# Five routed tiles fetched ahead, ranks and sends moved up, scores at the segment's end

## The edit

Four things are changed together.

- `xg` gets six buffers in place of three and `ry` four in place of two. GpSimd fetches five tiles before it waits for the stores of `h` (`h_out`), and from then on stays five tiles ahead instead of two.
- In the scan segments the scores (`logits`) go from behind the transposes (about step 15) to step 31, the last of the segment.
- The ranks of the first part and its first six sends go in front of the last y and its norm; the other 22 and the 8 of the second part come behind the norm's statistics and behind the second rank. The third `down` goes in front of the transposes of y.
- `find_rows` is cut into six pieces that stand between the shared experts' last jobs. The expert of each tile is worked out in the second piece and signalled there (`experts_ready`, which the weight loads wait for); the rows to fetch come with the last one (`fetch_ready`).

```diff
+XBUF = 6
+YBUF = 4
-BEHIND = {... "second": (10, 16), "up": (15, 30), ...}
+BEHIND = {... "second": (10, 14), "logits": (31, 32), "up": (15, 30), ...}
-AFTER = [("ytrans", 4), ("norm2", 1), ("rank0", 1), ("down", 2), ("norm2", 4), ("second", 5), ("choose1", 1), ("hidden", 4),
-         ("rank1", 1), ("hidden", 12), ("tables", 1), ("down_last", 3), ("first_tile", 1), ("down_last", 1)]
+AFTER = [("down", 1), ("ytrans", 4), ("norm2", 1), ("send", 1), ("down", 1), ("norm2", 4), ("second", 5), ("choose1", 1), ("hidden", 4),
+         ("rank1", 1), ("send", 1), *[("hidden", 2), ("tables", 1)] * 6, ("down_last", 3), ("first_tile", 1), ("down_last", 1)]
...
-    beside[NSTEP + 3].append(("down", last - 1, 1))
+    beside[NSTEP + 2] += [("down", last - 1, 1), ("rank", 0), ("send", 0, 0, 3)]
...
-                elif x[0] == "rank":
+                elif x[0] == "send":
...
-                    for t in range(*PARTS[part]):
+                    for t in range(x[2], x[3]):
...
-            pool.wait_ge(experts_ready, 1)
+            pool.wait_ge(fetch_ready, 1)
...
             def fetch_tile(j):
-                if j >= 3:
-                    pool.wait_ge(xgt_full, j - 2)
-                    pool.wait_ge(share_ready, j - 2)
-                    pool.wait_ge(aim_ready, j - 2)
+                if j >= XBUF:
+                    pool.wait_ge(xgt_full, j - XBUF + 1)
+                    pool.wait_ge(share_ready, j - XBUF + 1)
+                    pool.wait_ge(aim_ready, j - XBUF + 1)
...
-            fetch_tile(0)
-            fetch_tile(1)
+            for j in range(XBUF - 1):
+                fetch_tile(j)
             pool.wait_ge(h_out, 16 * 2 * B)
             def tile(j):
...
-                if j + 2 < RT:
-                    fetch_tile(j + 2)
+                if j + XBUF - 1 < RT:
+                    fetch_tile(j + XBUF - 1)
                 if j:
                     put(j - 1)
...
                 elif kind == "x2trans" ...:
                     if s and k == 0:
                         pe_has_read(act, ("up3", s - 1, NSH * KH - 1))
+                        pe_has_read(act, ("logits", s - 1))
...
-                if y >= 2:
-                    act.wait_ge(y_out, 16 * (y - 1))
+                if y >= YBUF:
+                    act.wait_ge(y_out, 16 * (y - YBUF + 1))
```

More of the change, by code:

```diff
@@ L101 @@
 AHEAD = {"norm1": (1, 6), "xtrans": (6, 8), "zproj": (8, 10), "bcproj": (10, 11), "softplus": (9, 12), "delta": (12, 14)}
-BEHIND = {"ytrans": (6, 8), "norm2": (8, 13), "second": (10, 16), "up": (15, 30), "gate": (16, 31), "mix": (17, 32)}
+BEHIND = {"ytrans": (6, 8), "norm2": (8, 13), "second": (10, 14), "logits": (31, 32), "up": (15, 30), "gate": (16, 31), "mix": (17, 32)}
 LATER = {"gather": (8, 13), "embed_next": (14, 30)}
@@ L106 @@
     {"embed": (0, 5), "norm1": (5, 9), "xtrans": (6, 10), "zproj": (10, 12), "bcproj": (12, 13), "softplus": (11, 14),
-     "delta": (14, 16), "ytrans": (6, 8), "norm2": (10, 13), "second": (12, 16), "up": (15, 30), "gate": (16, 31), "mix": (17, 32),
+     "delta": (14, 16), "ytrans": (6, 8), "norm2": (10, 13), "second": (12, 16), "logits": (31, 32), "up": (15, 30), "gate": (16, 31), "mix": (17, 32),
      "gather": (9, 14), "embed_next": (16, 30)},
@@ L144, in jobs @@
             out["norm2"] = [("stats2", p)] + [("norm2", p, k) for k in range(nk)]
-            out["second"] = [("x2trans", p, k) for k in range(nk)] + [("logits", p)]
+            out["second"] = [("x2trans", p, k) for k in range(nk)]
+            out["logits"] = [("logits", p)]
             out["up"] = [("up", p, j) for j in range(NSH * KH)]
@@ L190, in schedule @@
         "second": [("x2trans", last, k) for k in range(KT)] + [("logits", last)],
-        "down": [("down", last - 1, k) for k in range(2, KT)], "first_tile": [("first_tile",)],
-        "rank0": [("rank", 0)], "choose1": [("choose", 1)], "rank1": [("rank", 1)], "tables": [("tables",)],
+        "down": [("down", last - 1, k) for k in range(2, KT)], "send": [("send", 0, 3, NT - KT), ("send", 1, NT - KT, NT)], "first_tile": [("first_tile",)],
+        "choose1": [("choose", 1)], "rank1": [("rank", 1)], "tables": [("tables", n) for n in range(6)],
         "hidden": [(x, last, j) for j in range(NSH * KH) for x in ("up", "gate")],
@@ L346, in embed_scan_moe @@
         ctx.enter_context(route_mem)
-        xg = sb("xg", [P, 3, DR], where=route_mem)
+        xg = sb("xg", [P, XBUF, DR], where=route_mem)
         xgT = sb("xgT", [P, 2, KD, P], where=route_mem)
@@ L350, in embed_scan_moe @@
         rgT = sb("rgT", [P, 2, KH, P], where=route_mem)
-        ry = sb("ry", [P, 2, D], where=route_mem)
+        ry = sb("ry", [P, YBUF, D], where=route_mem)
         aim = sb("aim", [P, RT], I32, route_mem)
         share = sb("share", [P, 2, RT], where=route_mem)
-        used = 3 * DR + 2 * KD * P + 4 * HID + 2 * D + 3 * RT
+        used = XBUF * DR + 2 * KD * P + 4 * HID + YBUF * D + 3 * RT
         shared_size = KD * NSH * HID * 2 + KH * NSH * D + (NSH * KH + KD + 2) * TXT
@@ L428, in embed_scan_moe @@
         experts_ready = sem("experts_ready")
+        fetch_ready = sem("fetch_ready")
         scattered = [sem("scattered0"), sem("scattered1")]
-        xg_in = [sem(f"xg_in{i}") for i in range(3)]
+        xg_in = [sem(f"xg_in{i}") for i in range(XBUF)]
         xgt_full = sem("xgt_full")
@@ L627, in put @@
                 pool.indirect_dma_start(
-                    a["out"], bass.IndirectOffsetOnAxis(ap=aim[:, j:j + 1], axis=0), ry[:, j % 2, :], None,
+                    a["out"], bass.IndirectOffsetOnAxis(ap=aim[:, j:j + 1], axis=0), ry[:, j % YBUF, :], None,
                     bounds_check=TOKENS + SPARE - 1, compute_op=ALU.add).then_inc(y_out, 16)
@@ L712, in fetch_tile @@
             def fetch_tile(j):
-                if j >= 3:
-                    pool.wait_ge(xgt_full, j - 2)
-                    pool.wait_ge(share_ready, j - 2)
-                    pool.wait_ge(aim_ready, j - 2)
+                if j >= XBUF:
+                    pool.wait_ge(xgt_full, j - XBUF + 1)
+                    pool.wait_ge(share_ready, j - XBUF + 1)
+                    pool.wait_ge(aim_ready, j - XBUF + 1)
                 pool.indirect_dma_start(
-                    xg[:, j % 3, :], None, sorted_x, bass.IndirectOffsetOnAxis(ap=fetch[:, j:j + 1], axis=0),
-                    bounds_check=BLANKS + P - 1, oob_is_err=False).then_inc(xg_in[j % 3], 16)
-            fetch_tile(0)
-            fetch_tile(1)
+                    xg[:, j % XBUF, :], None, sorted_x, bass.IndirectOffsetOnAxis(ap=fetch[:, j:j + 1], axis=0),
+                    bounds_check=BLANKS + P - 1, oob_is_err=False).then_inc(xg_in[j % XBUF], 16)
+            for j in range(XBUF - 1):
+                fetch_tile(j)
             pool.wait_ge(h_out, 16 * 2 * B)
             def tile(j):
-                pool.wait_ge(xg_in[j % 3], 16 * (j // 3 + 1))
-                nc.gpsimd.tensor_copy(aim[:, j:j + 1], xg[:, j % 3, D:D + 1]).then_inc(aim_ready, 1)
-                if j + 2 < RT:
-                    fetch_tile(j + 2)
+                pool.wait_ge(xg_in[j % XBUF], 16 * (j // XBUF + 1))
+                nc.gpsimd.tensor_copy(aim[:, j:j + 1], xg[:, j % XBUF, D:D + 1]).then_inc(aim_ready, 1)
+                if j + XBUF - 1 < RT:
+                    fetch_tile(j + XBUF - 1)
                 if j:
@@ L734, in finish @@
                 put(j - 1)
-                for i in range(j, min(j + 2, RT)):
-                    pool.wait_ge(xg_in[i % 3], 16 * (i // 3 + 1))
+                for i in range(j, min(j + XBUF - 1, RT)):
+                    pool.wait_ge(xg_in[i % XBUF], 16 * (i // XBUF + 1))
                 pool.wait_ge(y_out, 16 * j)
@@ L925, in xtrans @@
             def xtrans(j):
-                pe.wait_ge(xg_in[j % 3], 16 * (j // 3 + 1))
+                pe.wait_ge(xg_in[j % XBUF], 16 * (j // XBUF + 1))
                 if j:
@@ L929, in xtrans @@
                 for h in range(KD):
-                    last = nc.tensor.transpose(psum[:, 0, h * P:(h + 1) * P], xg[:, j % 3, h * P:(h + 1) * P], ident[:, :])
+                    last = nc.tensor.transpose(psum[:, 0, h * P:(h + 1) * P], xg[:, j % XBUF, h * P:(h + 1) * P], ident[:, :])
                 last.then_inc(xgt_full, 1)
@@ L1148, in gated_out @@
                 act.wait_ge(share_ready, y + 1)
-                if y >= 2:
-                    act.wait_ge(y_out, 16 * (y - 1))
-                nc.scalar.activation(ry[:, y % 2, :], psum[:, 7, 0:D], ACT.Identity,
+                if y >= YBUF:
+                    act.wait_ge(y_out, 16 * (y - YBUF + 1))
+                nc.scalar.activation(ry[:, y % YBUF, :], psum[:, 7, 0:D], ACT.Identity,
                                      scale=share[:, 0, y:y + 1]).then_inc(ry_ready, 1)
@@ L1381, in item @@
                 elif kind == "tables":
-                    find_rows()
+                    find_rows(x[1])
             def choose(part):
@@ L1442, in place_rows, with find_rows @@
                 last.then_inc(slots_ready, 1)
```

(50 more changed lines are left out.)

## The computation

```python
h = concat(tok(x), txt(x_txt))                       # embeddings, 256 wide
h = h + scan(_layernorm(h), ...)                     # h_t = exp(d A) h + d x B;  y = C h + D x
xf = _layernorm(h)
shared = sum(ffn(xf, sw1[i], sw2[i], sw3[i]) for i in range(2))    # silu(x w1) * (x w3) @ w2
logits = xf @ router_w.T + expert_bias
rw, sel = top_k(logits, 2); rw = softmax(rw)
out = shared + sum(combine[:, e] * ffn(xf, w1[e], w2[e], w3[e]) for e in range(8))
return h + out
```

## Baseline

| What | Value |
|---|---|
| time, median of 3 runs | 732.35 us (731.25 to 736.26) |
| profiled execution: its own time, its span | 733.05 us, 731.2 us |
| PE busy | 621.4 us (85%) |
| DVE busy | 399.6 us (55%) |
| ACT busy | 262.8 us (36%) |
| POOL busy | 404.0 us (55%) |
| PE busy in 460 to 480 us, granted clock | 7.87 us, 0.77 |
| PE busy in 550 to 600 us, granted clock | 48.57 us, 1.00 |
| POOL L679, the sends | 36, 1018 ns each |
| POOL L717, the fetches | 41, 1072 ns each |
| POOL L627, the adds to `out` | 39, 1589 ns each |

### Its profile

How to read it: one execution, slowest core, us unless ns; L and a number is a source line. 1 busy time by engine, 2 the same in 40 slices (tenths; PEclk the granted TensorE clock), 3 DMA queues, 4 the chain that set the end, 5 groups by cost and what they waited for, 6 DMA issues and landing times.

```text
span 731.2 us, 10293 instructions
## 1 busy us (share of the span) xinstructions
PE 621.4 (85%) x3124; PEld 418.9 (57%) x3124; DVE 399.6 (55%) x771; ACT 262.8 (36%) x548; POOL 404.0 (55%) x387
## 2 busy tenths in 40 slices
PE   3763977887899998999699899568999999998992
PEld 2521524542444644336333564468998999897991
DVE  4347687899667996899969754601111211111110
ACT  0356446545545455553445121011222222222220
POOL 3117668665956655685658367523455545553552
PEclk9975676898599996999799999879999999999997
DMA  6035764223151332417100084446887888777782
GB/s 161 1 85 99 183 210 88 67 61 85 21 113 25 77 76 31 103 29 153 35 1 1 1 264 166 159 162 193 234 250 220 227 232 249 225 224 218 193 243 30
DMA packets 36856, 94.95 MB, mean 130 GB/s; under 512 B 6950, under 2 KB 21926, under 8 KB 31168
## 3 DMA queue, kind: packets, MB, share of 16 engines
q1 hardware_dynamic: 24382, 77.67, 36.9%
q0 software_dynamic: 10592, 15.86, 11.0%
q10 hardware_dynamic: 1826, 0.73, 0.4%
HBM read 65.82 MB, written 12.47 MB: 107 GB/s over the span
## 4 chain that ended last, share of the span: by engine, by line
PE 55%; DMA 10%; DVE 10%; issue 9%; POOL 9%; ACT 5%; SPq 1%; POOLq 0%; DVEq 0%; ACTq 0%
PE psum L941 13%; PE psum L899 13%; PE psum L952 8%; DMA xg<-sorted_x,fetch 5%; POOL sorted_x L679 5%; PE psum L778 4%; PE psum L909 3%; DVE ring L1233 3%; PE psum L762 3%; DVE ring L1216 3%; DMA out<-ry,aim 2%; ACT psum L1012 1%; PE psum L845 1%; POOL ring L645 1%; PE psum L885 1%
## 5 line engine op out<-in xcount | busy, mean ns | idle before, releaser
L645 POOL TENSOR_TENSOR ring<-ring,c_rows 128x512 f32<-128x512 f32 (+1 forms) x144 | 175.2, 1223 | 77.0 <-DVE ring L1233 63.0
L1233 DVE TENSOR_TENSOR_SCAN ring<-psum,after_image,ring 128x512 f32<-128x512 f32 x128 | 163.6, 1279 | 38.4 <-ACT psum L1012 34.9
L941 PEld LDWEIGHTS psum<-xgT,wr 128*128 128x128 f32 x1248 | 146.6, 193 | 2.8 <-ACT xgT L1159 0.7
L941 PE MATMUL psum<-xgT,wr 128*128 128x128 f32 x1248 | 146.8, 276 | 0.5 <-ACT xgT L1159 0.5
L1492 DVE TENSOR_TENSOR rgT<-rsilu,psum 128x512 f32<-128x512 f32 x39 | 26.8, 688 | 182.5 <-PE psum L941 182.5
L627 POOL DMA_INDIRECT out<-ry,aim x39 | 62.0, 1589 | 114.9 <-ACT ry L1151 88.6
L1012 ACT ACTIVATE psum<-repeated,a_neg 128x512 f32<-128x512 f32 (+1 forms) x160 | 97.6, 628 | 35.0 <-DVE ring L1233 34.9
L1216 DVE TENSOR_TENSOR ring<-repeated,psum 128x512 f32<-128x512 f32 x128 | 84.8, 663 | 1.4 <-issue 1.4
L952 PE MATMUL psum<-w2r,rgT 128*128 x312 | 75.5, 385 | 4.6 <-issue 3.0
L899 PE MATMUL psum<-x2T,w1s 128*128 128x512 f32 (+1 forms) x160 | 73.5, 586 | 2.6 <-DVE tanh_h L1354 2.6
L909 PE MATMUL psum<-w2s,gated 128*128 128x256 f32 (+1 forms) x288 | 67.4, 390 | 3.5 <-POOL gated L688 2.5
(11 more groups left out here) (181 smaller groups left out, 682.9 us busy)
## 6 DMA issues: line engine op xcount, KB each, us to landing
wr<-in_w SPq DMA_DIRECT2D x41, 1024.0 KB, 5.5
repeated<-steps_in SPq DMA_DIRECT2D x32, 512.0 KB, 8.4
c_rows<-bc_rows SPq DMA_DIRECT2D x16, 256.0 KB, 3.7
w2r<-in_w SPq DMA_DIRECT2D x8, 512.0 KB, 9.3
out<-h_all SPq DMA_DIRECT2D x4, 512.0 KB
repeated<-steps_in SPq DMA_DIRECT2D x8, 148.0 KB, 3.3
w1s<-in_sw SPq DMA_DIRECT2D x1, 1024.0 KB, 11.2
w3s<-in_sw SPq DMA_DIRECT2D x1, 1024.0 KB, 11.6
```

The lines of the kernel that those rows point to most:

```text
L645: nc.gpsimd.tensor_tensor(r, r, c, ALU.mult).then_inc(hc_ready, 1)
L941: last = nc.tensor.matmul(psum[:, bank, m * P:(m + 1) * P], wr[:, j % WBUF, g, k, m * P:(m + 1) * P], xgT[:, j % 2, k, :], start=(k == 0), ...
L1233: v.tensor_tensor_scan(r, decay[i % 2][:, 0:len(js) * WIDTH[s]], r, start, ALU.mult, ALU.add).then_inc(state_ready, 1)
```

## Timing with the edit

Faster: a run takes 0.64% less time than it did.

Over 20 runs of each, the kernel took 729.31 us (724.93 to 741.79) where the kernel before took 733.74 us (730.12 to 749.48): ratio 0.9936, 95% interval 0.9909 to 0.9963, about 4.7 us faster. The profiled execution took 729.89 us, with a span of 728.1 us.

A forecast was written before the change was run, and what follows sets the result against it. GpSimd's 36 indirect sends were taken to bound the handover, and TensorE the tiles except for late fetches. 732.35 - 5 (handover) - 4 (first tiles) - 9 (steady tiles) = 714.4 us, say 715; range 707 to 724 us.

The forecast's parts named there:

- 9 us for late fetches: Steady routed tiles: 35 tiles lost 9.8 us to late fetches; fetching five tiles ahead removes nearly all, 9 us.
- 4 us at the first tiles: First routed tiles: five fetches ahead of the store of h remove the third tile's stall and some low clock, 4 us.
- The moved scores give nothing sure: Scan segments: moving the scores to the segment's end was given no sure gain and no term in the sum.
- Ranks in front of the last y, 5 us: Handover from scan to routed experts: sends may start at 413.95 in place of 418.93, 4.98 us earlier.
- TensorE has idle time for that: Handover: six sends ahead of the norm on GpSimd delay the shared experts some 6 us, which TensorE's idle time covers.
- Weights loaded earlier, so that they no longer share the DMA with the last sends, 1.5 us back: Handover: three expert weights load earlier and stop sharing the DMA with the last sends, about 1.5 us back.
- The adds, named among the ways to be slower: Routed tiles, slower side: one-at-a-time output adds become the limit at about 5.9 us each; with two other delays, 742 us.

## Looking back

### Why the prediction was wrong

The forecast was 715 us, 18 us faster than before, in a range of 707 to 724; measured were 729.31 us, 4.4 us below the 733.74 of before (ratio 0.9936, 0.9909 to 0.9963). The cause is twofold, and both parts are terms that the forecast's sum put at nothing. The scores at the segments' ends delay the first routed tile by about 9.7 us and so undo the early ranks; and the adds to the output, one at a time, cannot follow TensorE once it runs without gaps, so that part of what TensorE wins is lost behind it. With two adds allowed at a time the kernel took 722.79 us, 6.5 less, and with the scores put back as well 713.06 us, another 9.7 less. Together that is the 16.25 us between the change and this kernel without both causes.

That 713.06 us is so near the forecast's sum of 714.4 is in part luck. Against the profiled kernel before, this run won 7.0 us up to the first up product (forecast 5) and 14.0 us in the tiles (forecast 13), but also 2.4 us behind the last up product, and it lost 3.5 us ahead of the first y of the scan; the sum had neither of the last two.

**Tiles, 9 us for late fetches and 4 us at the first tiles: right.** From the first up product to the last it took 222.67 us before and 208.70 us after, 14.0 us less: 4.2 us of it up to the fourth up product and 9.8 us behind it. With the deeper buffers alone, in the kernel before, the same stretch also took 208.70 us. Every run with six buffers has this figure to 0.01 us, as TensorE has no gap in it: 38 x 5.52 us is 209.8, less about 1 us at the first tiles, where no result product is in between.

**"The moved scores give nothing sure": the step that failed first.** It put the move at nothing without a reason. With the scores alone moved, in the kernel before, the time rose from 734.52 to 738.56 us (ratio 1.0063, 1.0023 to 1.0103). In the changed kernel VectorE adds the result of one of the last shared-expert `down` products before it chooses the experts, and the choice began 343.6 us after the first y of the scan, against 334.3 us with the scores put back. Of these 9.3 us, 4.2 us had built up by the last y but one (388.88 us after the change). The other 5.1 us arise behind it. TensorE computes the scores from 408.25 to 412.5 us, right ahead of that `down`: 4.2 us. The granted clock was 0.81 from 408 to 412 us and 0.55 from 412 to 418 us (1.00 in both in the kernel before), and the `down` took 6.1 us where it takes 3.7 us with the scores at their old place: 2.4 us. There TensorE had stood idle for 1.48 us ahead of the `down`, time that the scores now fill: 4.2 + 2.4 - 1.5 = 5.1 us. The first send then came 351.6 us after the first y, and 342.3 us with the scores back: the same 9.3 us.

**Ranks in front of the last y, 5 us: right for the mechanism, hidden by the scores.** The choice, the ranks and the first send follow each other; from the start of the choice to the first send it took 14.3 us before and 8.0 us after, 6.3 us less. The start of the choice in the kernel before:

```profile
408.41 0.26 DVE L1395 TENSOR_REDUCE top<-logit 128x14 f32<-128x112 f32 x1
```

With the scores back the first send came 8.4 us earlier than before, counted from the first y, and the first up product 6.8 us earlier (407.5 against 414.3 us). But the choice itself was 2.1 us earlier there (334.3 against 336.4 us), which no early rank explains, so about 5 us of the 6.8 are left for the early ranks and the cut `find_rows` together. With the late scores nothing was left of it: 417.2 us, 2.8 us later than before.

**"TensorE has idle time for that": wrong.** Six sends ahead of the norm were to delay the shared experts by 6 us. Counted from the start of the choice, the norm's last step on GpSimd came 18.1 us later after the change and 11.8 us before, and the shared experts began 26.9 us later against 19.7: a delay of 7.3 us. (By the clock of the execution they began at 445.9 us against 428.1; the rest is the late choice.) TensorE's slack of 13 us did not cover this with all that moved beside it. Its first transpose of a fetched tile came at 488.86 us with no wait, where in the kernel before it had waited 12.96 us:

```profile
480.83 0.66 PE L930 MATMUL psum<-ident,xg 128*128 128x128 f32 x2 [12.96 <-DMA xg<-sorted_x,fetch]
```

With the scores put back it had no wait either. With ranks and sends put back behind the norm and the scores left at the end, the first up product started 2.9 us earlier, counted from the first y, although the sends started 4.4 us later. So in the changed kernel as it stood, the early ranks delayed the routed tiles.

**Weights loaded earlier, so that they no longer share the DMA with the last sends, 1.5 us back: wrong as a mechanism.** After the change the first three weight loads were issued from 467.05 us on, and the last send at 474.76 us; the sends of that time took 6.6 us (median, 462 to 480 us) to land, against 2.6 us before. GpSimd's wait for them shrank from 6.49 to 5.47 us only. Where ranks and sends stood behind the norm, the loads were issued at 457.02 us, well ahead of the last send at 477.87 us, and that wait was 2.44 us.

**The adds, named among the ways to be slower but put at nothing in the sum: the other step that failed.** The forecast had 5.9 us for an add there. In the kernel before the adds kept up with the results, one every 5.81 us on average. After the change a result is due every 5.52 us, and from 666.67 us on, where the chain that ended last leaves TensorE, the adds were issued 5.80 us apart. Over all 39 the distance was 5.65 us, since the earlier ones still waited for their results. The delay from the start of writing a result to its add grew from 1.3 us to 8.5 us at the end, and with the deeper buffers alone to 13.5 us. The stretch from the last up product to the end was 22.15 us before, 26.87 after, 31.78 with the deeper buffers alone, and 19.65 with two adds at a time. This last run has the same number of adds beside the same weight loads, so it is their waiting for each other, and not the DMA load alone, that costs 7.2 us after the change (26.87 against 19.65), and 11.8 us where the scores are put back (31.55 against 19.74). The kernel waits for each add because a token's two experts may add to one row: by the Trainium skill, page "DMA: Bandwidth & Descriptors", section "Rules for kernel authors", an accumulating DMA reads its destination and writes it later, so that another access in between is lost, and one should wait for the earlier DMA's semaphore. No run here broke that rule; the two adds at a time went to different tensors, and the output then lacks the odd tiles' part.

Sum of the profiled spans: +3.3 ahead of the first y, +2.8 to the first up product, -14.0 in the tiles, +4.7 behind them make -3.1 us, from 731.2 to 728.1.

Open are three things. The first is the 3.3 us ahead of the first y, where no instruction was moved. In eight profiled executions this point came at 72.1 to 72.2 us where the granted clock from 20 to 40 us was 1.00 (the kernel before, and with the deeper buffers alone), at 74.8 to 75.6 us where it was 0.91, and at 79.3 us where it was 0.81; whether the clock differs by chance or by the program's build was not tried. The second is the fourth part of the change, `find_rows` cut into pieces, which no run took out by itself. Two kernels with late scores and late ranks differ by it and by the deeper buffers: their first up products came 414.3 and 419.3 us after the first y, 5.0 us apart, while in the kernel before the deeper buffers moved that point by 0.05 us. So the cut seems to be worth about 5 us there, by the profiled executions alone. The third is why one add lands in 3.7 us and another in over 6.

### What to carry to other kernels

When a buffer is deepened so that one stage no longer stalls, ask of every serial chain beside it for its period under load: the adds kept up with a stalling engine (a result every 5.81 us) but not with the same engine without stalls (adds 5.80 us apart, results every 5.52 us), and once a chain sets the pace its lag adds up tile by tile to the end. A small job on the busiest engine is not free where it stands last in a row that others wait for: 4.2 us of scores right ahead of the product that the choice needs delayed it by 5.1 us, beside 4.2 us lost earlier in the scan. And where a change has several parts, price each one even if its sign is unclear; two parts here cancelled each other.

### What the hardware showed beyond that

- The granted clock of TensorE fell to its lower level (0.50, 1.2 GHz) while TensorE was busy all the time, in or right behind the score products, which have 8 moving columns. After the change these began at 408.25 us; the clock was 1.00 up to 410 us, 0.76 from 410 to 411, 0.50 from 411 to 416, and 1.00 again from 418 us on. In the kernel with the scores alone moved TensorE was busy 4.00 of 4 us from 408 to 412 us and 6.00 of 6 us from 412 to 418 us, at a clock of 0.73 and 0.61. The kernel before had 1.00 in both stretches, but it has the same fall where its own scores stand, from 359.33 us on, busy 2.00 of 2 us in each of these stretches:

```profile
361.00:363.00 2.00, 2.00 (x13) 1.93 (x12) 2.00 (x3) 0.02 (x1) 1.49 (x2) 0.68 0.00 0
363.00:365.00 2.00, 2.00 (x10) 0.44 (x10) 2.00 (x3) 0.78 (x2) 1.49 (x2) 0.50 0.00 0
```

- An indirect add of 128 rows of 1 KB took 3.7 us at least, 4.0 us in the middle and 6.3 us at most to land after the change; with the deeper buffers alone up to 7.8 us. Weight loads ran beside most of them (about 236 GB/s from 600 to 650 us). Of two issued after the loads had ended, one took 4.77 us and one 3.78 us; with the scores put back three such adds took 4.08, 3.72 and 3.89 us. That the weight loads lengthen the slowest ones fits this, but was not isolated. The Trainium skill, page "DMA: Bandwidth & Descriptors", section "Latency and other measured facts", says that a lighter load on HBM makes a DMA's fixed cost smaller; these figures agree with that only in part, as the add issued at 696.95 us took 3.80 us beside the loads.
